# Second attention stage with keys on the partitions, sums by columns of ones, stored context parts and constants loaded ahead

### What does this kernel compute?

```python
def _L1_xattn_ref(hidden_states, audio_tokens, attention_mask, Wq, bq, Wk, bk, Wv, bv, Wo, bo, ln_gamma, ln_beta, residual_scale):
    q, k, v = proj(hs, Wq, bq, S), proj(at, Wk, bk, T), proj(at, Wv, bv, T)
    scores = jnp.clip(jnp.einsum('bhsd,bhtd->bhst', q, k) / scale, -50.0, 50.0)
    scores = jnp.clip(jnp.where(attend, scores, -10000.0), -50.0, 50.0)
    probs = jax.nn.softmax(scores, axis=-1)
    probs = probs / (probs.sum(axis=-1, keepdims=True) + 1e-08)
    ctx = jnp.einsum('bhst,bhtd->bhsd', probs, v)
    delta = jnp.clip(residual_scale, 0.0, RES_SCALE_MAX) * (ctx @ Wo.T + bo)
    return (delta - mu) / jnp.sqrt(var + EPS_LN) * ln_gamma + ln_beta
...
    x = x + jnp.tanh(g_xattn[0]) * _L0_xattn_ref(_layernorm(x, axis=-1), ctx_2048, ...)
    x = x + jnp.tanh(g_ffn[0]) * _L0_ffn_ref(_layernorm(x, axis=-1), ...)
    x = x + jnp.tanh(g_xattn[1]) * _L1_xattn_ref(_layernorm(x, axis=-1), ctx_2048, mask_BxS2_ik0, ...)
    x = x + jnp.tanh(g_ffn[1]) * _L1_ffn_ref(_layernorm(x, axis=-1), ...)
```

### What does the change do?

attention1 puts the keys on the partitions of the scores. The cap then has one bound per partition, the exponentials are used as they stand, and the sums come out of the weighing of the values, from two columns of ones (times 1 + 1e-8) beside each 32 columns of values; the division follows on 256 columns, then two transposes of the result. ScalarE writes the spread keys itself, with scale and bias of each half. The context's two 16-bit parts are stored by attention0 in DRAM and loaded by attention1. Constants and mask (now 128 x 64) are loaded while experts0 runs. The bias of the output is a product with a row of ones, that of the values is added to the turned result. The pipeline has seven lags in place of four.

```diff
@@ attention0
+            def store_context(t):
+                for k, part in enumerate((kv_hi, kv_lo)):
+                    for c in range(DC):
+                        sp.dma_start(context_dram[:, bass.ds((t * 2 + k) * D + c * P, P)]
+                                     .rearrange("p (b s) -> p b s", b=NB), part[:, c, 0::3, :]).then_inc(kv_out, 16)
...
                 sp.wait_ge(po_clo, last(1, t, 1))
+                if not (isinstance(t, int) and t == 0):
+                    store_context(t - 1)
                 sp.dma_start(ctx32[:, :, :, :], ctxT[:, bass.ds(t * D, D)]
...
                 act.wait_ge(pe_proj, last(14, t, max(USE["v0"], USE["v1"])))
+                if not (isinstance(t, int) and t == 0):
+                    act.wait_ge(kv_out, 64 * t)
                 act.activation(kv_hi[:, :, 0::3, :], ctx32[:, :, :, :], ACT.Copy).then_inc(ac_xhi, 1)
@@ experts0
         def _(sp):
+            later.load(sp)
             for k in range(2):
@@ attention1, SyncE
-                for k in range(2):
-                    sp.dma_start(ctx32[:, :, :, k, :], a["ctxT"][:, bass.ds(n * D, D)]
-                                 .rearrange("p (c b s) -> p c b s", c=DC, b=NB)).then_inc(ctx_in, 16)
+                sp.dma_start(cT[:, odd, :, :, :].rearrange("p h c k -> p (h c k)"),
+                             context_dram[:, bass.ds(t * 2 * D, 2 * D)]).then_inc(ctx_in, 16)
@@ attention1, TensorE
-            def turn_P(p, half):
...
+            def scores(t):
...
+                for b in range(NB):
                     for h in range(DC):
+                        for r in range(STRIPS):
+                            strip = slice(r * STRIP, (r + 1) * STRIP)
+                            i = pe.matmul(score[:, r, (b * DC + h) * S:(b * DC + h + 1) * S], kz[strip, h, b, :, :],
+                                          qT[strip, h, b * S:(b + 1) * S], start=True, stop=True)
+            def weigh(t, b):
...
+                        i = pe.matmul(outp[b * S:(b + 1) * S, m * STRIDE:(m + 1) * STRIDE], E[:, b, r, h, :],
+                                      vz[:, b, m, :], start=True, stop=True)
+            def turn_context(t):
...
+                    i = pe.transpose(fin[:, h * P:(h + 1) * P], cx[:, h * P:(h + 1) * P], ident[:, :])
+            def iteration(g, odd):
+                if g[3] is not None:
+                    weigh(g[3], 0)
+                    weigh(g[3], 1)
+                if g[5] is not None:
+                    route(g[5], (v_ylo, g[5]), (v_log, g[6]), (v_xlo, g[2]))
+                if g[2] is not None:
+                    scores(g[2])
+                if g[1] is not None:
+                    turn_x(g[1], (v_log, g[5]), (v_xlo, g[2]), (v_ylo, g[5]))
+                if g[3] is not None:
+                    turn_context(g[3])
+                if g[2] is not None:
+                    value(g[2], (odd + 2) % 2)
+                if g[3] is not None:
+                    result(g[3])
+                if g[4] is not None:
+                    turn_y(g[4], (v_xlo, g[1]), (v_log, g[5]), (v_ylo, g[5]))
+                if g[1] is not None:
+                    query_key(g[1], (odd + 1) % 2)
@@ attention1, VectorE
-            def normalize(p, half):
-                dve.tensor_reduce(s, e, AX_X, ALU.add).then_inc(v_sum, 1)
...
-                dve.tensor_tensor(e, e, s.unsqueeze(2).broadcast_to([P, 8, S]), ALU.mult).then_inc(v_norm, 1)
+            def cap(t, b):
...
+                dve.tensor_scalar(E[:, b, :, :, :].rearrange("p r h q -> p r (h q)"),
+                                  score[:, :, b * DC * S:(b + 1) * DC * S], -LIMIT / SCALE1,
+                                  bound[:, bass.ds(t * NB + b, 1)], ALU.max, ALU.min).then_inc(v_cap, 1)
+            def normalize(t):
...
+                dve.reciprocal(total[:, :, :], parts[:, :, STRIP:]).then_inc(v_norm, 1)
...
+                                  total[:, :, :].unsqueeze(3).broadcast_to([P, DC * STRIPS, 2, HD1]),
+                                  ALU.mult).then_inc(v_norm, 1)
+            def iteration(g, odd):
+                center(g[4]); fetch(g[0]); low_y(g[5]); add_delta(g[4]); standard_x(g[1]); normalize(g[3])
+                keep_logits(g[5]); moments_y(g[4]); cap(g[2], 0); cap(g[2], 1); standard_y(g[4]); low_x(g[1])
+                add_row(g[0], 0); moments_d(g[3]); add_row(g[0], 1); moments_x(g[0])
@@ attention1, ScalarE
+            def keep_key(t):
...
+                for h in range(DC):
+                    for j in range(2):
+                        i = act.activation(kz[:, h, :, j, :], proj[:, D + h * P:D + (h + 1) * P]
+                                           .rearrange("p (b s) -> p b s", b=NB), ACT.Identity,
+                                           bias=key_bias[:, h, j:j + 1], scale=key_scale[:, j:j + 1])
+            def iteration(g, odd):
+                high_y(g[5]); exponentials(g[3], 1); keep_query(g[2]); keep_key(g[2]); high_x(g[1])
+                turned_context(g[3]); keep_value(g[2]); exponentials(g[2], 0)
@@ attention1, GpSimd
+            def iteration(g, odd):
+                root_d(g[4]); root_x(g[1]); gather(g[0]); root_y(g[4]); add_beta(g[1])
```

More of the change, by code:

```diff
@@ L1483, with __init__, load, attention1 @@
 SCALE1 = HD1**-0.5
-def attention1(nc, NT, a, consts, X, sorted0, dest, weight, wq, wk, wv, router, ident, tgates, logits, yT):
+class Constants1:
+    def __init__(self, nc, stack, NT, a):
+        sb = lambda name, shape, dt=F32: stack.enter_context(nc.sbuf_tensor("a1_" + name, shape, dt))
+        self.wo = sb("wo", [P, DC, D])
+        self.bq = sb("bq", [P, DC])
+        self.bk = sb("bk", [P, DC])
+        self.bv = sb("bv", [P, DC])
+        self.bo = sb("bo", [1, D])
+        self.gamma = sb("gamma", [P, D])
+        self.beta = sb("beta", [P, D])
+        self.rs = sb("rs", [P, 1])
+        self.gates = sb("gates", [P, 4])
+        self.mask = sb("mask", [P, NT * NB], I32)
+        self.landed = stack.enter_context(nc.semaphore("a1_const_in"))
+        self.loads = [(self.wo[:, :, :], a["a1_wo"].rearrange("p (c d) -> p c d", c=DC)), (self.bq[:, :], a["a1_bq"]),
+                      (self.bk[:, :], a["a1_bk"]), (self.bv[:, :], a["a1_bv"]), (self.bo[:, :], a["a1_bo"]),
+                      (self.gamma[:, :], a["a1_gamma"].partition_broadcast(P)),
+                      (self.beta[:, :], a["a1_beta"].partition_broadcast(P)),
+                      (self.rs[:, :], a["a1_rs"].partition_broadcast(P)),
+                      (self.gates[:, 0:2], a["g_ffn"].partition_broadcast(P)),
+                      (self.gates[:, 2:4], a["g_xattn"].partition_broadcast(P)), (self.mask[:, :], a["mask"])]
+        self.LOADED = 16 * len(self.loads)
+    def load(self, sp):
+        for dst, src in self.loads:
+            sp.dma_start(dst, src).then_inc(self.landed, 16)
+def attention1(nc, NT, k1, consts, X, sorted0, context_dram, dest, weight, wq, wk, wv, router, ident, tgates, logits,
+               yT):
+    LAGS = 6
+    STRIDE = STRIP + 2
     with ExitStack() as ctx:
@@ L1592, in walk @@
         def walk(engine, iteration):
[L1594 to L1619, removed]
+            tiles = lambda n: tuple(n - l if 0 <= n - l < NT else None for l in range(LAGS + 1))
+            first = LAGS + (NT - LAGS) % 2
+            for n in range(first):
+                iteration(tiles(n), n % 2)
@@ L1621, in _, with load_context @@
+            with engine.Fori(0, (NT - first) // 2) as half:
+                for k in range(first, first + 2):
+                    iteration(tuple(half * 2 + (k - l) for l in range(LAGS + 1)), k % 2)
+            for n in range(NT, NT + LAGS - 1):
+                iteration(tiles(n), n % 2)
         @block.sync
         def _(sp):
[L1623 to L1629, removed]
+            def load_context(t, odd):
+                if not (isinstance(t, int) and t < 2):
+                    sp.wait_ge(e_v, last(1, t - 1, 1))
+                    sp.sem_inc(s_turn, 1)
+                if not (isinstance(t, int) and t == 0):
+                    sp.wait_ge(ctx_in, 16 * t)
+                sp.dma_start(cT[:, odd, :, :, :].rearrange("p h c k -> p (h c k)"),
+                             context_dram[:, bass.ds(t * 2 * D, 2 * D)]).then_inc(ctx_in, 16)
@@ L1630, in load_context @@
+            load_context(0, 0)
+            load_context(1, 1)
+            with sp.Fori(0, (NT - 2) // 2) as half:
                 for k in range(2):
-                    sp.dma_start(ctx32[:, :, :, k, :], a["ctxT"][:, bass.ds(n * D, D)]
-                                 .rearrange("p (c b s) -> p c b s", c=DC, b=NB)).then_inc(ctx_in, 16)
-            with sp.Fori(0, NT) as n:
-                load_context(n)
+                    load_context(half * 2 + (2 + k), k)
         @block.gpsimd
@@ new lines, in root_y, with add_beta @@
+            def root_y(t):
+                pool.wait_ge(v_sty, last(2, t, 2))
+                power(2, p_ry, t, 2)
+            def add_beta(t):
+                if isinstance(t, int) and t == 0:
```

(194 more changed lines are left out.)

517 lines of the change are left out of this document (147 added, 370 removed).

### What did one profiled run look like?

The page is one execution under the profiler, slowest core; times in us unless marked ns, Lnnn a source line. Parts: engine busy times, 40 slices in busy tenths (PEclk is TensorE's granted clock), DMA queues, the critical chain, the costliest instruction groups (busy, mean ns, idle before and its releaser), DMA issues. The chain is left out here.

```text
span 2096.1 us, 48009 instructions
## 1 busy us (share of the span) xinstructions
PE 1773.0 (85%) x13414; PEld 1273.5 (61%) x13415; DVE 1376.9 (66%) x2920; ACT 1089.6 (52%) x3153; POOL 1062.8 (51%) x1492
## 2 busy tenths in 40 slices
PE   3199999999999999998888899988177777777399
PEld 1077777777777777776445555555155655555276
DVE  4677777777787777776534444444278888886543
ACT  3477777777777777776542222222044444443133
POOL 3177776777777677773001111111188888886000
PEclk9599999999999999999999999999689999998699
DMA  4200000000000000010521111111321111110011
GB/s 151 69 16 28 28 28 28 23 18 28 28 28 28 27 22 20 28 50 18 183 73 45 50 50 50 50 50 45 58 52 40 40 40 40 40 40 17 13 38 38
DMA packets 107205, 89.83 MB, mean 43 GB/s; under 512 B 50465, under 2 KB 97569, under 8 KB 107169
## 3 DMA queue, kind: packets, MB, share of 16 engines
q1 hardware_dynamic: 100640, 71.54, 11.8%
q0 software_dynamic: 6528, 17.83, 3.2%
HBM read 67.31 MB, written 22.02 MB: 43 GB/s over the span
## 5 line engine op out<-in xcount | busy, mean ns | idle before, releaser
L1303 POOL DMA_INDIRECT e_rows<-y,e_now x72 | 68.3, 949 | 395.6 <-DVE e_now L1437 395.3
L946 ACT ACTIVATE score<-score,nb,rqT 128x128 f32<-128x128 f32 x512 | 224.3, 449 | 1.3 <-DVE nb L774 1.3
L420 POOL TENSOR_TENSOR q<-q 128x512 f32<-128x512 f32 x128 | 159.2, 1277 | 20.7 <-DVE q L752 20.7
L791 DVE TENSOR_TENSOR attnT_lo<-outp,attnT_hi 128x512 f16<-128x512 f32 x128 | 87.8, 686 | 104.9 <-ACT attnT_hi L960 104.9
L1416 ACT ACTIVATE e_iThi<-e_turn_i 128x512 f16<-128x512 f32 x72 | 43.0, 597 | 217.5 <-PE e_turn_i L1361 217.5
L1446 DVE TENSOR_TENSOR e_iTlo<-e_turn_i,e_iThi 128x512 f16<-128x512 f32 x72 | 49.8, 692 | 158.5 <-ACT e_iThi L1416 158.5
L622 PE MATMUL outp<-wo_hi,attnT_hi 128*128 128x256 f16 x512 | 140.6, 275 | 1.4 <-DVE attnT_lo L791 1.4
L622 PE MATMUL outp<-wo_lo,attnT_hi 128*128 128x256 f16 x512 | 140.2, 274 | 0.0
L622 PE MATMUL outp<-wo_hi,attnT_lo 128*128 128x256 f16 x512 | 140.2, 274 | 0.0
L589 PE MATMUL score<-kT,qT 128*128 128x128 f32 x1024 | 135.2, 275 | 0.0
L612 PE MATMUL outp<-PT,v 128*128 128x256 f32 x512 | 131.9, 380 | 3.8 <-DVE attnT_lo L791 3.8
(11 more groups left out here) (323 smaller groups left out, 5824.6 us busy)
## 6 DMA issues: line engine op xcount, KB each, us to landing
sorted<-e_result SPq DMA_DIRECT2D x72, 128.0 KB, 1.7
split_b_stage<-in_e_w SPq DMA_DIRECT2D x16, 512.0 KB, 4.3
a_ctx<-in_ctxT SPq DMA_DIRECT2D x64, 128.0 KB, 2.4
raw<-rope_tables SPq DMA_DIRECT2D x192, 32.0 KB, 2.0
xt<-in_x SPq DMA_DIRECT2D x32, 128.0 KB, 2.2
ctx<-in_ctxT SPq DMA_DIRECT2D x32, 128.0 KB, 2.1
rope_tables<-table SPq DMA_DIRECT2D x4, 1024.0 KB, 4.5
xres<-in_x SPq DMA_DIRECT2D x32, 128.0 KB, 2.1
```

The costliest lines, as they stand in the source:

```text
L420: pool.tensor_tensor(y, y, z, ALU.add).then_inc(po_add, 1)
L791: dve.tensor_tensor(attnT[1][:, part, w // 2, :], outp[:, :].rearrange("p (h s) -> p h s", h=2 * GROUP), attnT[0][:, part, w // 2, :], ALU ...
L946: i = act.activation(part, part, ACT.Exp, bias=nb[:, w % 2, m:m + 1], scale=rqT[:, w // 2, pair:pair + 1], accum_out=es[:, w % 2, m:m + 1])
L1303: pool.indirect_dma_start(rows[:, k, :], None, y1, bass.IndirectOffsetOnAxis(ap=now[:, k:k + 1], axis=0)).then_inc(rows_in[k], 16)
```

### What were the times without the change?

| what | us |
|---|---|
| median of 3 runs | 2099.93 |
| profiled execution, its own time | 2097.94 |
| profiled execution, span | 2096.1 |
| TensorE busy | 1773.0 |
| VectorE busy | 1376.9 |
| ScalarE busy | 1089.6 |
| GpSimd busy | 1062.8 |

### What did the forecast say?

It took the second attention's tile to be bound by the loop through the engines, at 9.4 us, no longer by VectorE. 2100 - 112 - 24 + 6 + 2 = 1972 us, 8 in 10 between 1936 and 2010 us.

### What happened to the run time?

New time over old: 0.9262, so faster.

The changed kernel takes 1942.66 us (1942.0 to 1944.62, 4 runs) against 2099.61 us for the kernel before: a ratio of 0.9262, with a 95% interval of 0.9249 to 0.9276. The span of the profiled execution falls from 2096.1 to 1940.2 us, by 155.9 us.

The account below looks back on a forecast made before the run.

Parts of the forecast that it names:

- The start of the stage: Second attention: constants loaded ahead remove 17.6 us from first load to gates; first normalised tile about 24 us earlier.
- The tile: Second attention: estimated 9.4 us a tile instead of 12.9; thirty-two tiles save 3.5 us each, 112 us.
- VectorE's new work: Second attention: row sums and probability product go, a half-size product comes; VectorE falls from about 11.0 to 8.3 us a tile.
- The loop: Second attention's new limit, 9.4 us: projections, ScalarE's key copies, scores, two caps, next tile's low part, projections; TensorE's other work in order.
- the removed operations: Second attention: VectorE loses sums and product, TensorE eight transposes (39.9 us of waits in 200 us), GpSimd three operations.
- the deeper pipeline: Second attention: the pipeline's ends give back some 6 us.
- the stores of context beside the first attention: First attention: context stores run beside a busy TensorE, charged 2 us.
- Its strongest rival: First attention: 128-byte context stores ahead of loads stall 5 us a tile, 160 us, giving 2130 us; slower got 0.05.

### Why was the prediction right, and what its reasons missed?

The forecast was 1972 us with a range of 1936 to 2010 us, faster at 0.94; the kernel takes 1942.66 us.

The main cause: a tile of the second attention, of which there are 32, falls from 12.87 to 8.71 us, 128.9 us of the 155.9 us by which the span is shorter. The operations that the change removes are worth a quarter of that by themselves: cut out of the kernel before or down to a few columns, they shortened the tile by 1.08 us and the kernel by 33 us. The rest comes from the new order of the pipeline, which spreads a tile's chain over more iterations, and from the operations that moved to another engine, both together and on top of the cuts. The second cause is the constants loaded ahead: the stage's start is 24.1 us shorter. That figure is read from the two traces; no run changed the loads alone.

Point by point. **The start of the stage.** The forecast put the first normalised tile 24 us earlier; the trace has 32.5 us from the first transfer to it before and 8.4 us after. That term was right.

**The tile.** The forecast put VectorE's new work at 8.3 us a tile and the tile at 9.4 us, held by a loop: projections, keys copied by ScalarE, scores, caps, the low part of the next tile, projections again, with TensorE's other work in its order. VectorE works 7.1 us and the tile is 8.71 us. VectorE's work was put too high mainly because the forecast left out the small operations on the row sums: in 200 us of the kernel before they take 9.0 and 6.1 us, about 1.0 us a tile, and one reciprocal of 0.25 us replaces them. Over 32 tiles the forecast saved 112 us, the traces show 128.9 us over 31.

The loop was half right. TensorE's list is what sets the tile of the changed kernel: TensorE is busy for 91% of the steady stretch, its waits in 200 us are 12.9 us for the load of context and 2.1 us for the copied keys, none for VectorE, and VectorE waits for TensorE's results. With that load let go one tile earlier the tile fell from 8.83 to 8.46 us over 19 tiles and TensorE was busy for 97%. So the loop closes through the context, whose load waits for the values of the tile before, and not through the caps as forecast; the forecast's loop did not have that load. No working was given for its 9.4 us, so that it came within 0.7 us is in part luck. The way through the caps is close behind: with 2.7 us of operations put back around them, VectorE's work grew by 1.9 us, TensorE began to wait for VectorE, 12.5 us in 200 us, and the tile grew by 1.56 us. The granted clock fell from 1.00 to 0.87 in the same run, so the 1.56 us are not VectorE's alone.

**What the reasons missed** is the part of the order. The forecast gave the removed operations as its reasons and booked the deeper pipeline only as a cost of 6 us. In the kernel before, with the sums and the product cut, VectorE lost 2.1 us a tile and the tile fell by 0.47 us (2074.7 us beside 2091.2 us). With GpSimd's key spread, context remainder and value bias cut it fell by 0.08 us, with both cuts by 1.00 us to 11.87 us, and with the transposes and copies of the probabilities gone as well to 11.79 us: 2057.5 us, 33 us in all. In the old order VectorE and GpSimd then wait for each other: in 200 us GpSimd stands 52.0 us for VectorE's moments, and VectorE 22.9 us for GpSimd's addition to the residual and 13.2 us for ScalarE's copy, because the chain of a tile's output, from the result over the norm to the turned rows, runs within one iteration. With VectorE work put back to 9.0 us a tile the changed kernel takes 10.27 us a tile; the old order with 8.6 us of it takes 11.79 us. So the rest of the change is worth 1.5 us a tile, 47 us over 31 tiles, at about the same VectorE work. This is not the order alone: the two kernels also differ in the scale and the residual addition of the result, which went from GpSimd into one operation each on VectorE, and in the loads of context.

The order was also tested from the new side: with the same work, but scores, weighing and division of a tile folded into one iteration, the kernel took 2253 us, longer than before the change, at a granted clock of 0.58. Which move brings how much was not tried; the waits of the old order point to the output chain, whose second norm now runs one iteration later than the result.

The Trainium skill, in "Perfetto Trace Analysis", section Identifying the Most-Contended Engine, says to find the engine with the highest occupancy and to optimise it first. The trace of before agrees that VectorE was that engine, with 85% of the stretch, but cutting 2.1 of its 11 us in the old order returned 0.47 us; the same page's advice, under Optimization Strategy, to find the gaps on that engine and what releases them names what was missing.

**The smaller terms.** The forecast charged 6 us for the deeper pipeline's ends; they are 3.5 us shorter than before. It charged 2 us for the stores of context beside the first attention; the second stage begins 0.5 us later. Its strongest rival, that the small stores hold up the first attention by 160 us, did not come: the stretch from 60 to 1000 us has 893.3 us of TensorE work before and 891.3 us after. These errors make up 28 us of the miss of 29 us: 17 us in the tiles, 9.5 us at the ends, 1.5 us in the stores.

### What carries over to other kernels?

When every engine runs a fixed list, an engine at 85% can be held by its list and not by its work: take the work out of it, and the waits for other engines grow in its place. Here a cut of 2.1 us of VectorE work returned 0.47 us a tile in the old order, while 1.9 us put back into the new one cost 1.56 us, a slower clock included. So look at who waits for whom in the steady stretch, and try to spread the chain of a tile over iterations, so that each engine's next operation waits for something of an iteration ago. Then look again: in the new order the limit was another engine, TensorE, and a load that was let go late. Constants that a later stage needs can be loaded while the stage before runs: here 17.6 us of the start were the wait for them.

### What did the runs show that was not expected?

TensorE's granted clock differed from run to run of the same stage, and not by the order alone. In the steady part it was 0.92 before and 0.99 in the old order with VectorE's and GpSimd's cuts; it was 1.00 in the changed kernel and 0.87 in the same order with VectorE work put back. With the softmax folded it was 0.58, mostly the lower level of 1.2 GHz, and the same weighing of the values took 3.23 us instead of 1.85 us. The Trainium skill, in "TensorE: Matmul & The Clock Gate", section Part 1: The HAM clock gate, states that the gate passes either half or all of the pulses. The page of the folded run fits that, with eleven slices in a row at 5 tenths where most others stand at 9; a slice is a mean, so it does not show the two levels by itself.

What a cut is worth depended on the other cut. The removal of 72 us of GpSimd's work in 340 us changed the tile by 0.08 us, though GpSimd had been busy for 83% of that stretch. With VectorE's sums and product cut as well, the same removal changed it by 0.53 us: the two engines waited for each other, and neither cut shows by itself what the other engine was holding.
